# One job for the head values, and the x1 transposes a slot later, in a software-pipelined graph-attention kernel

**Profiler page.** One profiled execution on the slowest core, in us unless ns is written; L12 is line 12 of the kernel. 1 busy time (PEld: TensorE's weight loads), 2 busy tenths in 40 slices (PEclk: granted clock), 3 DMA queues, 4 the chain that ended last, 5 costly groups with the idle time before them and its releaser, 6 DMA issues. The chain is left out here.

```text
span 983.3 us, 19124 instructions
## 1 busy us (share of the span) xinstructions
PE 918.5 (93%) x6608; PEld 715.0 (73%) x6608; DVE 734.8 (75%) x1719; ACT 702.6 (71%) x1505; POOL 515.0 (52%) x342
## 2 busy tenths in 40 slices
PE   0989999999999999999999999999999999999955
PEld 0678787877868787786877878687787878777733
DVE  0767768787787878778787877878787787878744
ACT  2778767777777777777777787777778777776622
POOL 1664555565555556556555655654555565455311
PEclk9999999999999999999999999999999999999977
DMA  4222113120321312023141202313120221200000
GB/s 125 76 58 73 38 46 77 43 57 23 65 57 45 77 44 57 23 54 68 44 78 44 54 26 54 69 44 79 44 55 24 53 70 44 68 1 1 12 12 12
DMA packets 65568, 49.08 MB, mean 50 GB/s; under 512 B 2752, under 2 KB 55232, under 8 KB 65472
## 3 DMA queue, kind: packets, MB, share of 16 engines
q1 hardware_dynamic: 65472, 47.85, 19.7%
HBM read 42.60 MB, written 5.24 MB: 49 GB/s over the span
## 5 line engine op out<-in xcount | busy, mean ns | idle before, releaser
L798 POOL TENSOR_TENSOR w_lo<-w,w_hi 128x1024 fp32r<-128x1024 f32 x128 | 306.5, 2395 | 207.7 <-DVE w_hi L649 207.6
L396 PE MATMUL score<-adj_r,w_hi 128*128 128x512 f32 x1024 | 303.3, 418 | 3.0 <-POOL w_lo L798 3.0
L553 ACT COPY probT<-flip 128x512 f32<-128x512 f32 x320 | 184.6, 577 | 142.8 <-PE flip L413 141.3
L396 PE MATMUL score<-adj_r,w_lo 128*128 128x512 f32 x1024 | 280.3, 395 | 0.0
L613 DVE TENSOR_SCALAR zero_pen<-score 128x512 bf16<-128x512 f32 x256 | 175.9, 687 | 125.3 <-PE score L396 123.6
L542 ACT ACTIVATE prob<-neg_h,neg_max 128x512 f32<-128x512 f32 x256 | 184.6, 721 | 76.6 <-DVE neg_max L623 76.5
L396 PEld LDWEIGHTS score<-adj_r,w_lo 128*128 128x128 f32 x1024 | 192.3, 188 | 46.6
L564 ACT ACTIVATE w<-f_all,f,row_scale 128x512 f32<-128x512 f32 x256 | 202.9, 814 | 11.8 <-DMA f_all<-f_rows_dram 10.4
L413 PEld LDWEIGHTS flip<-ident,prob 128*128 128x128 f32 x1280 | 155.3, 141 | 71.3 <-issue 43.2
L623 DVE CUSTOM_DVE_ANT_0 neg_h<-score,zero_pen 128x512 f32<-128x512 f32 x256 | 177.0, 691 | 33.4 <-DVE zero_pen L613 0.2
L396 PEld LDWEIGHTS score<-adj_r,w_hi 128*128 128x128 f32 x1024 | 174.2, 190 | 37.4 <-issue 9.1
(11 more groups left out here) (64 smaller groups left out, 861.2 us busy)
## 6 DMA issues: line engine op xcount, KB each, us to landing
adj_sb<-in_adj SPq DMA_DIRECT2D x16, 1024.0 KB, 5.3
f_all<-f_rows_dram SPq DMA_DIRECT2D x64, 256.0 KB, 9.9
xT_sb<-in_xT SPq DMA_DIRECT2D x16, 256.0 KB, 2.9
x_sb<-in_x SPq DMA_DIRECT2D x16, 256.0 KB, 6.0
out<-out_sb SPq DMA_DIRECT2D x16, 256.0 KB, 2.4
f_rows_dram<-f_rows SPq DMA_DIRECT2D x16, 64.0 KB, 1.5
wp<-in_w SPq DMA_DIRECT2D x1, 64.0 KB, 1.8
uv_row<-in_v SPq DMA_DIRECT2D x1, 64.0 KB, 2.9
```

What stands on the lines that cost most here:

```text
L396: mm = nc.tensor.matmul(score[s % RING][:], part[:, b, i * P:(i + 1) * P], adj_r[t.p][:, b, :], start=(part is w_hi[k] and b == 0), stop=( ...
L553: nc.scalar.copy(probT[t.group(s)][:, s % NB, :], flip[s % 2][:]).then_inc(s_probT, 1)
L798: nc.gpsimd.tensor_tensor(w_lo[h % 2][:, part, :], w[h % 2][:, part, :], w_hi[h % 2][:, part, :].bitcast(F32), ALU.subtract).then_inc(s_lo, 1)
```

**Starting point.**

| what | value |
|---|---|
| time, median of 3 | 988.27 us |
| the profiled execution's own time | 985.21 us |
| its span | 983.3 us |
| PE (TensorE matmul) busy | 918.5 us, 93% |
| DVE (VectorE) busy | 734.8 us, 75% |
| ACT (ScalarE) busy | 702.6 us, 71% |
| POOL (GpSimd) busy | 515.0 us, 52% |
| mean granted TensorE clock | 0.988 of full |
| head values, matmuls of line 427 | 69.2 us busy, 2048 instructions |
| DMA, mean over the span | 50 GB/s |

**Task.**

```python
# layer 0, per graph; support = x @ weight as 4 heads of 32 columns
logits = f1[row] + f2[col]                    # f1, f2: support times weight_u, weight_v
w      = leaky_relu(logits, 0.2)              # [4, 512, 512]
masked = w @ adj                              # the large product
attn   = softmax(where(masked != 0, masked, -inf))
out    = attn @ support                       # "head values"
x1     = layernorm(x + tanh(out + bias + x @ proj_w.T + proj_b))
# layer 1
q, k, v = relu(x1 @ Wq.T + bq), relu(x1 @ Wk.T + bk), relu(x1 @ Wv.T + bv)
h      = clip(q @ k.T * adj, 0, CLAMP_HI) - NEG_PENALTY * (1 - adj)
out    = layernorm(x1 + softmax(h) @ v)
```

**Modification.** The head values of all four heads become one job in the next turn's slot 3, with 512 columns in each matmul (128 before) and the four heads, not the four row blocks, side by side in the PSUM bank. Each head then has its own `probT` buffer (five in place of two). The `x1t` job moves from slot 9 to 10; q moves from 10 to 11, where k stays, and k writes the `headsT` bank. In slot 3 the values stand ahead of the flip of slot 0. The four row sums of ScalarE move from slots 2 to 5 into slot 2, ahead of the `headsT` copy, which moves from slot 3 to slot 2's end, ahead of the copy of slot 0's flip. To make room, x has one buffer, and v's two intermediate buffers and `wuv` are gone.

```diff
-VALUES = {3: -1, 7: 3, 11: 7, 16: 11}
+VALUES = 3
-ROWSUMS = {2: (0,), 3: (1,), 4: (2,), 5: (3,)}
+ROWSUMS = {2: (0, 1, 2, 3)}
-NEXT_JOBS = {3: "f2", 5: "f1", 7: "sp0", 8: "sp1"}
-PREV_JOBS = {4: "heads", 9: "x1t", 10: "q", 11: "k", 12: "v", 16: "o0", 17: "o1", 18: "o2", 19: "o3"}
+NEXT_JOBS = {3: ("f2",), 5: ("f1",), 7: ("sp0",), 8: ("sp1",)}
+PREV_JOBS = {4: ("heads",), 10: ("x1t",), 11: ("q", "k"), 12: ("v",),
+             16: ("o0",), 17: ("o1",), 18: ("o2",), 19: ("o3",)}
...
-        return (self.p + s // NB) % 2
...
+        return H if DENSE <= s < DENSE + NB else UNITS[s % SLOTS - s % NB]
...
-        probT = [sb(f"probT{i}", [P, NB, N]) for i in range(2)]
+        probT = [sb(f"probT{i}", [P, NB, N]) for i in range(H + 1)]
...
-            def head_values(t, s):
...
+            def head_values(t):
+
+                o = 1 - t.p
+                pe.wait_ge(s_probT, t.tile(-1) + 1)
+                if due(t.g - 1):
+                    pe.wait_ge(s_headsT, t.g - 1)
+                    pe.wait_ge(s_side_read, t.side_base)
                 for b in range(NB):
-                    for i in range(NB):
-                        mm = nc.tensor.matmul(headsT[i * D:(i + 1) * D, h, :], support[p][:, b, h * D:(h + 1) * D],
-                                              probT[t.group(s)][:, i, b * P:(b + 1) * P],
-                                              start=(b == 0), stop=(b == NB - 1), tile_position=(0, i * D))
+                    for h in range(H):
+                        mm = nc.tensor.matmul(headsT[h * D:(h + 1) * D, :], support[o][:, b, h * D:(h + 1) * D],
+                                              probT[h][:, :, b * P:(b + 1) * P],
+                                              start=(b == 0), stop=(b == NB - 1), tile_position=(0, h * D))
...
-                if due(t.side[name]):
+                if name == "k":
+                    pe.wait_ge(s_headsT, t.g)
+                elif due(t.side[name]):
                     pe.wait_ge(s_side_read, t.side[name])
...
+                elif name == "k":
+                    mm = nc.tensor.matmul(headsT[:], wk_sb[:], x1T[:], start=True, stop=True)
...
-                    if s in t.job and t.job[s][0] != "o":
-                        side_job(t, s)
+                    for name in t.job.get(s, ()):
+                        if name[0] != "o":
+                            side_job(t, name)
+                    if s == VALUES and t.prev:
+                        head_values(t)
                     if s != DENSE:
                         for r in t.due_now(s, LAG_T):
                             flip_tile(t, r)
...
-                    if s in VALUES and t.has_tile(VALUES[s]):
-                        head_values(t, VALUES[s])
...
-                    if s == 3 and t.prev:
-
-                        act.wait_ge(s_value, g * H)
-                        if due(t.side_base):
-                            act.wait_ge(s_side, t.side_base)
-                        nc.scalar.copy(headsT_sb[:], headsT[:]).then_inc(s_headsT, 1)
                     if t.has_tile(s):
                         exp_tile(t, s)
-                    for r in t.due_now(s, LAG_C):
-                        copy_flipped(t, r)
...
+                    if s == VALUES - 1 and t.prev:
+
+                        act.wait_ge(s_value, g)
+                        if due(t.side_base):
+                            act.wait_ge(s_side, t.side_base)
+                        nc.scalar.copy(headsT_sb[:], headsT[:]).then_inc(s_headsT, 1)
+                    for r in t.due_now(s, LAG_C):
+                        copy_flipped(t, r)
```

More of the change, by code:

```diff
@@ L83, in side_jobs, with in_order @@
     return dict(sorted(jobs.items()))
-NEXT_ORDER = [job for _, job in sorted({**NEXT_JOBS, **PREV_JOBS}.items())]
+def in_order(jobs):
+    return [name for _, names in sorted(jobs.items()) for name in names]
+NEXT_ORDER = in_order({**NEXT_JOBS, **PREV_JOBS})
 class Turn:
@@ L100, in __init__ @@
         if fixed and g < 0:
-            jobs = {0: "f2", 1: "f1", 17: "sp0", 19: "sp1"}
+            jobs = {0: ("f2",), 1: ("f1",), 17: ("sp0",), 19: ("sp1",)}
         self.job = jobs
@@ L105, in __init__ @@
             self.round = {s: which for s, which in ROUND.items() if which[0] < H} | EARLY_ROUND
-        order = {name: i for i, name in enumerate(jobs.values())}
-        full = len(side_jobs(True, True))
-        part = len(NEXT_JOBS)
+        order = {name: i for i, name in enumerate(in_order(jobs))}
+        full = len(NEXT_ORDER)
+        part = len(in_order(NEXT_JOBS))
         if fixed and g < 1:
@@ L111, in __init__ @@
         elif fixed and g == GRAPHS:
-            base = 2 * part + full * (GRAPHS - 2) + len(PREV_JOBS)
+            base = 2 * part + full * (GRAPHS - 2) + len(in_order(PREV_JOBS))
         else:
@@ L186, in build @@
         uv_row = sb("uv_row", [P, 2, P])
-        wuv = sb("wuv", [P, 2, P])
         w_f = sb("w_f", [P, D])
@@ L197, in build @@
         half = sb("half", [P, NB])
-        x_sb = [sb(f"x_sb{i}", [P, NB, F]) for i in range(2)]
+        x_sb = sb("x_sb", [P, NB, F])
         xT_sb = sb("xT_sb", [P, N])
@@ L226, in build @@
         prob = [sb(f"prob{i}", [P, N]) for i in range(RING)]
-        probT = [sb(f"probT{i}", [P, NB, N]) for i in range(2)]
+        probT = [sb(f"probT{i}", [P, NB, N]) for i in range(H + 1)]
         scrap = sb("scrap", [P, N], BF16)
-        headsT_sb = sb("headsT_sb", [P, H, P])
+        headsT_sb = sb("headsT_sb", [P, N])
         recip = sb("recip", [P, NB, H])
@@ L245, in build @@
         kT = sb("kT", [P, N])
-        v_pre = sb("v_pre", [P, NB, P])
-        v_biased = sb("v_biased", [P, NB, P])
         v_sb = sb("v_sb", [P, NB, P])
@@ L261, in build @@
         flip = [ps(f"flip{i}", [P, N]) for i in range(2)]
-        headsT = ps("headsT", [P, H, P])
+        headsT = ps("headsT", [P, N])
         side = ps("side", [P, N])
@@ L267, in build @@
         s_weights = sem("weights_loaded")
-        s_x = [sem(f"x_loaded{i}") for i in range(2)]
+        s_x = sem("x_loaded")
         s_xT = sem("xT_loaded")
@@ L370, in _ @@
                         load(bk_col[:], bk)
+                if t.heads:
                     if t.prev:
@@ L374, in _ @@
                         sp.nop(nofuse=True)
-                    sp.dma_start(x_sb[q][:], rows(x, g + 1)).then_inc(s_x[q], 16)
+                    sp.dma_start(x_sb[:], rows(x, g)).then_inc(s_x, 16)
                 if not t.fixed or g >= 2:
@@ L415, in flip_tile, with side_job @@
                 mm.then_inc(s_flip, 1)
-            def head_values(t, s):
[L421 to L424, removed]
+            def head_values(t):
[4 more added lines that the diff above has]
+                    pe.wait_ge(s_side_read, t.side_base)
                 for b in range(NB):
-                    for i in range(NB):
-                        mm = nc.tensor.matmul(headsT[i * D:(i + 1) * D, h, :], support[p][:, b, h * D:(h + 1) * D],
-                                              probT[t.group(s)][:, i, b * P:(b + 1) * P],
-                                              start=(b == 0), stop=(b == NB - 1), tile_position=(0, i * D))
+                    for h in range(H):
+                        mm = nc.tensor.matmul(headsT[h * D:(h + 1) * D, :], support[o][:, b, h * D:(h + 1) * D],
+                                              probT[h][:, :, b * P:(b + 1) * P],
+                                              start=(b == 0), stop=(b == NB - 1), tile_position=(0, h * D))
                 mm.then_inc(s_value, 1)
-            def side_job(t, s):
-                name = t.job[s]
+            def side_job(t, name):
                 if name in ("f2", "sp0", "sp1"):
@@ L458, in side_job @@
                 elif name == "heads":
-                    for h in range(H):
-                        mm = nc.tensor.transpose(side[:, h * P:(h + 1) * P], headsT_sb[:, h, :], ident[:])
+                    for b in range(NB):
+                        mm = nc.tensor.transpose(side[:, b * P:(b + 1) * P], headsT_sb[:, b * P:(b + 1) * P], ident[:])
                 elif name == "x1t":
@@ L463, in side_job @@
                         mm = nc.tensor.transpose(side[:, b * P:(b + 1) * P], x1[:, b, :], ident[:])
-                elif name in ("q", "k"):
-                    mm = nc.tensor.matmul(side[:], (wq_sb if name == "q" else wk_sb)[:], x1T[:], start=True, stop=True)
+                elif name == "q":
+                    mm = nc.tensor.matmul(side[:], wq_sb[:], x1T[:], start=True, stop=True)
+                elif name == "k":
+                    mm = nc.tensor.matmul(headsT[:], wk_sb[:], x1T[:], start=True, stop=True)
                 elif name == "v":
@@ L493, in _ @@
                             flip_tile(t, r)
-                    if t.job.get(s, "")[0:1] == "o":
-                        side_job(t, s)
-                    if s in VALUES and t.has_tile(VALUES[s]):
-                        head_values(t, VALUES[s])
+                    for name in t.job.get(s, ()):
```

(43 more changed lines are left out.)

**Predicted.** TensorE, busy 93% of the span, was taken to bound the kernel. A turn's 2.8 + 0.3 - 1.05, about +2.05 us, times 15, with -3 and +2 at the ends, made 1,018 from 988.3, shaded to 1,015 us, range 985 to 1,030.

**After the run.** The kernel now needs 2.7% more time.

The kernel with the change takes 1014.83 us (median of four runs, 1011.93 to 1018.23) against 988.41 us before in the same comparison: a ratio of 1.0266 (95% interval 1.0233 to 1.0300), slower by 26 us. The profiled execution's span is 1013.1 us, against 983.3 us.

What follows compares the result with a forecast made beforehand.

Steps and rivals of the forecast that it cites:

- TensorE bounds: Whole kernel: TensorE, busy 93% of the span, sets the time; its own stream and new waits are what count.
- The longer job in slot 3: Slot 3: one head-value job of 3.6 to 4.1 us, VectorE and ScalarE run dry, +2.8 us before slot 4.
- The piece in slot 16: Slot 16: its head-value piece goes, -1.05 us a turn.
- The time of slots 7 and 11: Slots 7 and 11: 2.1 us of pieces not regained; late x1T, q and k copies, +0.3 us at first dense score.
- The sum: A full turn: 2.8 + 0.3 - 1.05 = about +2.05 us, times 15 is +31 us; 1,018, shaded to 1,015.
- the last turn: End of the kernel: the last turn gains about 2 us in length.
- turn 0: Start of the kernel: turn 0 loses its three pieces, -3 us.
- The way to the other side: Slots 4 to 9: VectorE sooner, x1T in time, x1 and x1T waits go, about 968 us; faster by over 0.2%: 0.14.

**Why the prediction was right.**

The main cause is a delay of the stretch that VectorE and ScalarE set from slot 4 on, made in two steps. The head values, one job of 3.62 us in slot 3 where a piece of 1.08 us stood, start that stretch 2.24 us later, and TensorE, freed of two pieces in it, idles there instead of gaining. The later x1 transposes then put ScalarE's copy of x1T behind the exponential of slot 9. With x1t, q and k alone put back a turn was 0.93 us longer than before, so the single job costs 0.93 us a turn net, and the later transposes the other 0.74 us. The part of a turn from the f2 projection in slot 3 to the first dense score grew by 2.79 us, the part behind it shrank by 1.13 us, and 15 turns of +1.66 us are 25 of the 26 us measured.

**TensorE bounds, but a share does not say where.** The prediction started from TensorE's 93% busy and then asked which wait ends last in each stretch. That held. In the kernel before, 1.5 us a turn of head-value work taken out of slots 7 and 11, 24.6 us in all, brought 1.3 us (0.15%); 0.77 us a turn taken out of slot 16, 12.3 us in all, brought 10.4 us (1.17%). The Trainium skill, in "Perfetto Trace Analysis", Identifying the Most-Contended Engine, advises optimizing the engine with the highest occupancy first, and adds that TensorE's matmul busy share is not a good measure of its headroom. These two runs show how far a share over the whole span can mislead: time of the same engine came back for the most part in one slot (10.4 of 12.3 us) and hardly at all in two others (1.3 of 24.6 us). The page's next section, Optimization Strategy, says to find the gaps within a regime and what blocks there. That agrees: the waits for x1, w_lo and kT rose from 17.6, 3.0 and 0.8 us to 23.2, 6.3 and 5.6 us when the work in slots 7 and 11 went.

**The longer job in slot 3: right, term too big.** The prediction put the job at 3.6 to 4.1 us and its cost before slot 4 at +2.8 us. The job took 3.62 us, but the way from the f2 projection to the score of slot 4 grew by only 2.24 us (1.96 to 4.20). The prediction priced the old piece at its own 1.05 us; a piece between other jobs also costs some 0.2 us ahead of it, which the job right behind the f2 projection doesn't (the last section has the rows). From slot 4 on the delay counts one to one: VectorE's masks of slots 4 and 9 came 2.24 and 2.23 us later, and with the job cut to a quarter (2.58 us shorter) a typical turn was 2.57 us shorter and the kernel took 977.8 us, 37 us less.

**The piece in slot 16 gives its time back: right.** -1.05 us was forecast, and the part of the turn behind the first dense score shrank by 1.13 us. With 0.77 us of that piece cut in the kernel before, a turn was 0.65 us shorter.

**The time of slots 7 and 11 doesn't come back: right, for the reasons given, term too small.** The copy of x1T was said to fall behind the exponential of slot 9, and the copies of q and k behind that of slot 8's flip, for +0.3 us up to the first dense score. The trace after has the x1T copy 3.65 us behind the start of slot 8's exponential (1.19 us before), waits of 1.70 us before q and 1.41 us before the first dense score, and the stretch from slot 4's score to the first dense score longer by 0.55 us (27.20 to 27.75), about twice the +0.3 forecast. With ScalarE's x1T copy alone put ahead of slot 9's exponential, the kernel took 989.9 us, as long as before. The prediction left out a third wait in that stretch, for GpSimd's w_lo before slot 8's score (9.9 us in all, 3.0 before). It did not delay x1T: the mask of slot 9, on which the copy hangs, came no later than slot 4's own delay.

**The sum.** +2.05 us a turn was forecast as 2.8 + 0.3 - 1.05, and 1.66 us measured, as 2.24 + 0.55 - 1.13: the first term was too big by 0.56, the second too small by 0.25, and the third gave 0.08 more back than forecast, so the errors partly cancel. The forecast sum made 1,018; shading it, for no reason that the trace gave, brought 1,015, against 1,014.8 measured. That nearness is luck: the runs themselves spread over 6 us. For the ends, +2 us was forecast for the last turn; in the profiled executions the end behind the full turns grew by 2.4 us. Whether turn 0 gave the -3 us forecast is open: the time up to the first full turn grew by 2.9 us instead, but the granted clock was 0.51 between 66 and 73 us there (1.00 before), and in three other kernels with the head values in their old slots this opening took 89 to 90 us (85.3 before, 88.2 after), so it varies by more than the term.

**The way to the other side did not come.** It asked that VectorE get through slots 4 to 9 sooner; nothing in the change made it do so. When two casts of VectorE were moved out of slots 4 and 5 into slot 3, the changed kernel took 982.1 us. With ScalarE's copies of x1T, q and k also placed a slot earlier it took 961.7 us, 2.85% faster than before, and below the 968 us that this way was given. Undoing the later x1t, q and k alone left 1003.3 us, about half of the slowdown. The two cures overlap: mending ScalarE's order (x1T, q and k) alone took 32 us off, moving the casts alone 33 us, both together 53 us.

**What to carry to other kernels.**

Work merged on the busiest engine pays only if the other engines have something to do meanwhile: before joining short jobs into a long one, look at what stands still at that place and move other engines' work into it. When a producer moves a slot later, look at what the engine that copies its result has ahead of that copy in its own order; moving the copy one slot in ScalarE's order was worth 25 us here, as much as the change had cost. And test where an engine's time counts by cutting the same work in two places: that told more than its busy share.

**What was unexpected of the hardware.**

The form of the job hardly matters, but its neighbours do. Sixteen matmuls of 512 columns took 3.62 us and sixty-four of 128 columns 3.68 us, in both cases with four 32-column tiles side by side. The same work in four jobs between others took 1.08 us each. A piece and the flip ahead of it, in the kernel before:

```profile
501.41 0.60 PE L413 MATMUL flip<-ident,prob 128*128 128x128 f32 x4
501.94 1.08 PE L427 MATMUL headsT<-probT,xw 128*32 128x128 f32 x32
```

The piece starts 0.53 us behind the flip's start, where a score stands 0.35 us behind a flip (498.24 and 498.59), and what follows the piece starts 1.01 us behind it (502.95). Four such pieces take 4.04 us from start to next start, and the one job of 128-column matmuls 3.61 us. As an estimate from these rows, standing alone costs a piece some 0.14 us behind it and 0.18 us ahead of it. The single job stands right behind the f2 projection, which uses 32-column tiles too, and starts only 0.25 us behind it. The Trainium skill, in "TensorEngine Tiling (Array Packing)", Key Properties, says that changing the tiling mode drains TensorE, and gives no price. The rows agree as far as they go; that the drain and nothing else makes the difference was not tried.

A cast of VectorE that takes 0.68 us took 2.59 us when GpSimd's split was running. The row of that split in the kernel with the change:

```profile
572.73 2.40 POOL L801 TENSOR_TENSOR w_lo<-w,w_hi 128x1024 fp32r<-128x1024 f32 x1
```

The cast started at 573.09 and ended at 575.68; the split ended at 575.13, 0.55 us before. The kernel before has the same cast at 2.60 us, so this is no effect of the change. The Trainium skill, in "SBUF — State Buffer", Who interferes with whom, says that a VectorE cast in a two-port mode and a GpSimd instruction exclude each other for a whole instruction. The rows agree: the cast ends as if it had run only when the split was over. That this cast runs in such a mode no trace shows. So the casts cost VectorE 3.3 us in slots 4 and 5, and 1.29 us in slot 3, where the split waits for the first of them. There another VectorE instruction is held up instead, to 2.07 us, in time that VectorE had to spare. Part of what moving them brought is this; how much was not measured by itself.
